# Other slots for three steps of the experts' pipeline beside a layer-0 attention

**Profile.** How to read it: one execution, slowest core, us unless ns; L and a number is a source line. 1 busy time by engine, 2 the same in 40 slices (tenths; PEclk the granted TensorE clock), 3 DMA queues, 4 the chain that set the end, 5 groups by cost and what they waited for, 6 DMA issues and landing times.

```text
span 916.7 us, 17565 instructions
## 1 busy us (share of the span) xinstructions
PE 774.0 (84%) x5680; PEld 681.7 (74%) x5681; DVE 527.9 (58%) x1520; ACT 339.0 (37%) x757; POOL 406.7 (44%) x407
## 2 busy tenths in 40 slices
PE   4999987999998899779778875398898899899990
PEld 2676755886888799666777774378898888899990
DVE  5456658745654653366743748867456556734443
ACT  2424523452444333244354343344464442122221
POOL 3002130105426364475524762445247566466652
PEclk9999998999999999899999998599999999999996
DMA  8000012003225454841323455214246566887755
GB/s 303 1 1 1 1 46 64 7 25 87 88 65 164 137 172 118 265 138 39 87 67 110 142 144 167 75 61 134 69 139 197 170 213 187 269 264 223 241 159 143
DMA packets 89820, 114.19 MB, mean 125 GB/s; under 512 B 10896, under 2 KB 64016, under 8 KB 89360
## 3 DMA queue, kind: packets, MB, share of 16 engines
q1 hardware_dynamic: 79760, 92.75, 33.1%
q0 software_dynamic: 9984, 20.47, 8.2%
HBM read 96.66 MB, written 16.52 MB: 123 GB/s over the span
## 4 chain that ended last, share of the span: by engine, by line
PE 60%; DVE 16%; DMA 7%; POOL 6%; ACT 5%; issue 4%; SPq 1%; DVEq 0%; POOLq 0%; ACTq 0%
PE PS L801 18%; PE PS L793 8%; PE PS L919 6%; PE PS L895 5%; PE PS L908 3%; PE PS L866 3%; PE PS L932 3%; POOL home L660 2%; PE PS L968 2%; DMA tile_x<-rows,token_at 2%; POOL rstd L673 2%; DMA home<-tile_y,home_at 2%; DVE X L1791 2%; POOL tile_x L642 2%; DMA normedT<-home 1%
## 5 line engine op out<-in xcount | busy, mean ns | idle before, releaser
L801 PE MATMUL PS<-tile_xT,weights_mem 128*128 128x128 f32 x2184 | 292.9, 281 | 23.0 <-DVE hidT L1459 10.1
L801 PEld LDWEIGHTS PS<-tile_xT,weights_mem 128*128 128x128 f32 x2184 | 273.7, 196 | 33.0 <-issue 18.1
L660 POOL DMA_INDIRECT home<-tile_y,home_at x156 | 158.0, 1013 | 235.6 <-ACT tile_y L1206 185.2
L642 POOL DMA_INDIRECT tile_x<-rows,token_at x156 | 155.7, 998 | 119.1 <-DVE home_at L1636 53.2
L793 PE MATMUL PS<-expert_mem,hidT 128*128 x1092 | 152.5, 280 | 2.7 <-issue 1.2
L1459 DVE TENSOR_TENSOR hidT<-act_g,PS 128x512 f32<-128x512 f32 (+1 forms) x140 | 87.1, 622 | 109.0 <-PE PS L801 79.9
L793 PEld LDWEIGHTS PS<-expert_mem,hidT 128*128 128x128 f32 x1092 | 136.6, 194 | 6.7 <-issue 5.3
L1217 ACT ACTIVATE act_g<-PS 128x512 f32<-128x512 f32 (+1 forms) x140 | 76.9, 549 | 173.1 <-PE PS L801 171.8
L1206 ACT ACTIVATE tile_y<-PS 128x128 f32<-128x128 f32 x117 | 32.5, 278 | 112.4 <-PE PS L793 112.1
L1206 ACT ACTIVATE attention_mem<-PS 128x512 f32<-128x512 f32 (+4 forms) x62 | 38.0, 622 | 84.9 <-PE PS L908 49.5
L895 PE MATMUL PS<-attention_mem 128*128 128x512 f32 x128 | 63.2, 620 | 4.0 <-ACT attention_mem L1206 4.0
(11 more groups left out here) (245 smaller groups left out, 1070.0 us busy)
## 6 DMA issues: line engine op xcount, KB each, us to landing
weights_mem<-in_wg SPq DMA_DIRECT2D x78, 256.0 KB
weights_mem<-in_wu SPq DMA_DIRECT2D x78, 256.0 KB
weights_mem<-in_wg SPq DMA_DIRECT2D x78, 176.0 KB
weights_mem<-in_wu SPq DMA_DIRECT2D x78, 176.0 KB
rows<-routed SPq DMA_DIRECT2D x4, 1024.0 KB
normedT<-home SPq DMA_DIRECT2D x16, 256.0 KB, 4.1
routed<-home SPq DMA_DIRECT2D x16, 256.0 KB, 5.2
tile_x<-rows,token_at POOLq DMA_INDIRECT x156
```

The costliest lines, as they stand in the source:

```text
L642: pool.indirect_dma_start(tile_x[:, t % X_BUFS, :], None, rows[l][g], bass.IndirectOffsetOnAxis(ap=token_at[:, n % 2, t:t + 1], axis=0)).t ...
L660: pool.indirect_dma_start(home[l][g], bass.IndirectOffsetOnAxis(ap=home_at[:, n % 2, t:t + 1], axis=0), tile_y[:, t % Y_BUFS, :], None).th ...
L801: mm = nc.tensor.matmul(bank(tile_banks(alone, c % 2)[m], j * P, (j + 1) * P), weights_mem[:, c % W_BUFS, m, j * P:(j + 1) * P], tile_xT[: ...
```

**Starting point.**

| | us |
|---|---|
| median of 3 runs | 919.69 |
| lowest and highest | 918.72, 927.67 |
| the profiled execution's own time | 918.72 |
| its span in the trace | 916.7 |

**Task.**

```python
x = x + attention0(layernorm(x))      # q, k with rotary; softmax(q k^T / sqrt(128)) v, then wo
n = layernorm(x)
logits = n @ gate_w                   # 8 experts
top_v, top_i = top_k(logits, 2)
top_p = softmax(top_v)
x = x + sum_over_chosen(top_p * (silu(n @ Wg[e]) * (n @ Wu[e])) @ Wd[e]) + (silu(n @ Sg) * (n @ Su)) @ Sd
```

**Modification.** The place behind the first scores (`0s`, `1s`) is taken out of every engine's program. Its step in batch 0 (the third routing step) goes to `0b0`, its step in batch 1 to `1a1`; the step at `1v` goes to `1qk1`, ahead of the value products. The sums are as before, so that all other steps stay where they are.

```diff
--- before.py
+++ after.py
@@ -83,8 +83,8 @@
 
 STEPS = {
     (0, 0): {
-        "0qk0": 1, "0qk1": 1, "0s": 1, "0b0": 1, "0a1": 2, "0b1": 1, "0b2": 1, "0a3": 1, "0b3": 1, "0a4": 1, "0b4": 1, "0a5": 1, "0b5": 1,
-        "0b6": 1, "0a7": 2, "0b7": 1, "1qk1": 1, "1v": 1, "1s": 1, "1a0": 1, "1b0": 1, "1a1": 1, "1b2": 1, "1b3": 1, "1a5": 1, "1b5": 1, "1b6": 1,
+        "0qk0": 1, "0qk1": 1, "0b0": 2, "0a1": 2, "0b1": 1, "0b2": 1, "0a3": 1, "0b3": 1, "0a4": 1, "0b4": 1, "0a5": 1, "0b5": 1,
+        "0b6": 1, "0a7": 2, "0b7": 1, "1qk1": 2, "1a0": 1, "1b0": 1, "1a1": 2, "1b2": 1, "1b3": 1, "1a5": 1, "1b5": 1, "1b6": 1,
         "1a7": 1, "1b7": 2, "routing0": 1, "routing1": 2, "routing2": 1, "routing4": 1, "routing5": 1, "routing6": 3, "routing7": 4,
         "routing8": 3, "routing9": 3, "routing10": 3, "routing11": 3, "routing12": 3, "routing13": 1,
     },
@@ -583,7 +583,7 @@
                 for bb in range(GB):
                     for hf in range(HALF):
                         tiles(f"{bb}qk{hf}")
-                    tiles(f"{bb}v", f"{bb}s")
+                    tiles(f"{bb}v")
                     for t in range(TILES_PER_BATCH):
                         tiles(f"{bb}a{t}", f"{bb}b{t}")
 
@@ -940,7 +940,6 @@
                         mm.then_inc(vo_ready, 1)
                 tiles(f"{bb}v")
                 scores(b, 0, alone)
-                tiles(f"{bb}s")
                 for t in range(TILES_PER_BATCH):
                     if alone:
                         if t + 1 < TILES_PER_BATCH:
```

**Forecast.** TensorE was taken to set the pace where a step stands in each slot, VectorE to lead in batch 0 until 152. 919.7 + 3.6 + 1.8 = 925.1 us; predicted 925.5, range 920.5 to 931.

**After the run.** New time over old: 1.0112, so slower.

| | before | changed |
|---|---|---|
| median of 6 runs each, us | 921.68 | 932.74 |
| lowest and highest | 918.72, 927.67 | 927.64, 938.17 |
| the profiled execution's own time | 918.72 | 928.47 |
| its span in the trace | 916.7 | 926.5 |
| mean granted clock of the profiled execution | 0.951 | 0.950 |

The ratio is 1.0112, with a 95% interval of 1.0066 to 1.016. One run of the variant with 20 matmuls (939.21 us) fell in a slower state and is left out of its median and means. All runs of the changed kernel lie above the median of before, and both kernels vary by several us from run to run.

The account below looks back on a forecast made before the run.

Parts of the forecast that it names:

- the mechanism: Slots behind both batches' first scores: emptied, they expose row maximum and exponential, some 2.5 us with hand-overs; no work is added.
- the clock term: Batch 0's emptied slot: TensorE's idle time can keep its granted clock low for the matmuls behind, 2 to 4 us.
- Batch 0: forecast 3.6 us: Routing steps 2 and 3 follow each other on VectorE, whose next copy comes at about 148.1 instead of 144.03.
- Batch 1: forecast 1.8 us: Slot behind the first scores emptied, its step costing 2.1 later: 1.0 us lost; uncovered copies of value products: 0.8 more.
- The exposed copy of the values: Batch 1, behind the value products: the moved step had covered their copies to SBUF; 0.8 us more.
- Two steps in a row: Places that now hold two steps: they have their buffers, so nothing was added to the sum.
- The base: Whole kernel before the change: 919.7 us, to which the forecast added its losses.
- The rival: Batch 0's VectorE-bound stretch: router matmuls there keep TensorE's clock full, some 5 us back, 919.5 us; no separate chance given.

**Why the prediction was wrong: the mechanism held, the clock term was too small.**

The forecast was 925.5 us, 920.5 to 931, with "within 1%" the likeliest; the kernel took 932.74 us, 1.1% over the 921.68 of before. The changed kernel was run in two series, with one trace in each.

**Main cause.** A slot is a place in the attention where a step of the experts' pipeline can stand. The slots behind the first scores of both batches were covered by a step, and are empty now. TensorE stands still for 2.56 us in each, the time of row maximum and exponential, and the steps cost their own time elsewhere. At full clock this is 3.0 us in batch 0 and 2.2 us in batch 1, and low clock behind the emptied slots adds to it: 1.6 us in the first trace of the changed kernel, 4.1 in the second. With batch 0's move alone the kernel took 927.72 us, with batch 1's alone 925.29, against 921.64: 6.1 and 3.65 us, together about the 9.7 that the changed kernel lost in the same series (931.35).

**Batch 0: forecast 3.6 us, measured 3.0.** The step was that VectorE would pick the first and the second expert in a row and reach its next copy at 148.1 instead of 144.03. It reached it at 150.35 in a trace that ran 2.8 us late, so at 147.6. With the third routing step put one slot later, so that the picks are apart again and only the slot is empty, 2.4 of the 3.0 us remain: the exposed latency is the larger part.

**Batch 1: forecast 1.8 us, measured 2.2 at full clock.** The exposed copy of the values was forecast at 0.8 us and took 0.78; the slot at 2.5 and took 2.56. Two steps in a row were thought to cost nothing, and cost under 0.1 us a pair: in each of the two places the pair took its two times 2.1 us. Most of the rest is an overlap that the sum left out: with a step behind them, the value products and the scores had it start 0.16 us before their own end by the trace, and where TensorE now waits for another engine this is gone, in two places.

**The step that failed: "the clock may add to it ... 2 to 4 us" was left out of the centre.** The medians differ by 11.1 us, and by 9.7 in the second series. Of this the forecast had 5.4 us for the two batches, met with 5.2 at full clock. The clock's term stood in that sum at nothing, and measured 1.6 and 4.1 us behind the two slots alone. Behind batch 1's idle slot the clock fell to the lower level in both traces, and the same transposes and scores took 1.6 and 1.7 us more; with 10 matmuls in the slot, whose result nobody reads, it stayed at 1.00 and nothing was lost to it. The forecast looked for this at batch 0 alone. There it was right in kind and in size: in one of the two traces the clock stayed at 0.50 through the slot, and the first tile came 2.4 us later than in the other, where none fell behind the slot.

The two pairs of traces add up. The first one of the changed kernel is 9.8 us longer than that of before: 2.8 at the start, 5.7 in the two batches, 1.3 in the remainder. The second is 13.6 us longer: 0.1, 8.3 and 5.2. In the batches, 5.2 us at full clock and the 1.6 and 4.1 behind the slots would be 6.8 and 9.3; they are 1.1 less because the trace of before lost 1.1 us to a low spell of its own in batch 0. The remainder does the same work. Over all eight traces it took 636.7 to 645.2 us, some 0.38 us more for each us of low clock in it. In before and in the two traces of the changed kernel it took 636.7, 638.0 and 641.9 us, at a granted clock of 0.94, 0.94 and 0.93.

Over the whole kernel, call 2 x (1 - mean granted clock) x span a run's low-clock time. In 23 runs of before its mean was 95.5 us, and the span grew by 0.36 us for each us of it (by 0.19 in 21 runs on another chip); two sets of 7 and 6 runs of the changed kernel had 104 and 101. Their 7 us more, the spells behind the two slots among them, are worth 2.5 us of the 9.1 that the mean spans differ by. Fitted to an equal 95 us, before has a span of 920.0 and both changed sets 926.7. That is 6.7 us, 1.5 more than the traces show at full clock. The same fit leaves 1.6 us over with batch 0's move alone and 2.0 with batch 1's, and what this leftover is stays open. Low clock further on isn't the main part of the loss: with the third routing step one slot later both slots are empty too, the low-clock time was 94 us, that of before on the same chip, and the kernel was 6.3 us slower than before. Whether the emptied slots raise it at all beyond themselves wasn't settled: the 10 matmuls that filled both brought it to 98 us and the time to 930.25, within the spread of the changed kernel.

The Trainium skill (TensorE: Matmul & The Clock Gate, Terms) puts the penalty of throttled time at that time times (1 - K/N), half of it at this level. Over the whole span the runs show 0.36 on one chip and 0.19 on the other, less than half. One reason shows in the first trace of the changed kernel: an attention product of batch 0 took 3.65 us instead of 1.97 while VectorE led without a gap, and nothing was lost. The measurement decides.

**The base.** The forecast added to 919.7 us, the median of three runs. 23 and 21 later runs gave 921.6 and 922.1, so 2 us of the miss are the base's.

**The rival** was that TensorE would keep its full clock in batch 0's stretch bound by VectorE, and give back 5 us. It did not come: in that stretch the clock fell in the first trace of the changed kernel too, on the product just named. Behind the second tile that trace is 1.1 us shorter than before (granted clock 1.00 over 52 us, and 0.94 before), but the change did not bring this: with batch 1's moves alone, batch 0 as before, the same stretch also took 52.0 us.

**What to carry to other kernels.**

In an attention pipelined like this one, the slot behind the first tile's scores is the place where it has nothing of its own to run under row maximum and exponential. A piece of independent work belongs there first. Removing it leaves the slot's whole latency open (2.56 us here, where 1.46 were open beside the step in batch 1), while the work still costs its time elsewhere. A forecast near 1% on a kernel whose runs vary by 10 us should take its base from more than three runs, and put the clock's share behind every idle slot it opens into the centre of the sum, not into the margin.

**What the runs showed of the hardware.**

The granted clock's low spells don't lie at the same work from run to run. Before the change has had any effect, the first eight projections took 7.13 us in the trace of before and 9.53 in the changed kernel's first:

```profile
16.22 7.13 PE L932 MATMUL PS<-normedT,par_sb 128*128 128x512 f32 x16 [0.69 <-ACT normedT L1206]
```

```profile
16.62 9.53 PE L932 MATMUL PS<-normedT,par_sb 128*128 128x512 f32 x16 [0.69 <-ACT normedT L1205]
```

They are the same instructions, and in the changed kernel's second trace they took 7.13 us as well. In the slow case the first 4.9 us hold 6 of the 16 and the next 4.7 us the others, so the clock seems to rise in their midst; the granted clock reads 1.00 throughout and does not show it. This makes 2.4 of the 2.8 us by which the trace runs late. The two traces of the changed kernel also differ over batch 0, from the end of the first attention to the second tile's addition (granted clock 0.91 and 0.84):

```profile
118.60:158.20 39.60, 30.23 (x149) 20.46 (x147) 25.39 (x76) 11.20 (x20) 6.91 (x6) 0.91 0.09 27
```

```profile
115.90:157.90 42.00, 32.71 (x149) 21.62 (x147) 25.34 (x76) 11.20 (x20) 6.90 (x6) 0.84 0.09 25
```

The same 149 matmul instructions were busy for 30.23 and 32.71 us. The Trainium skill (TensorE: Matmul & The Clock Gate, Part 1) says that the gate's monitor runs freely and isn't reset at a kernel's start, so that the ramp varies between runs of one kernel; the changed kernel's two traces, with 9.53 and 7.13 us, agree.

Low clock often follows an idle slot of 2.56 us, and not always. Eight such slots stand empty in the traces; behind six of them the second tile's scores took 2.59 to 3.53 us, and behind the other two 1.88: batch 0 in the first trace of the changed kernel, and batch 1 with its moves alone. Behind the eight slots that held a step or matmuls it was 1.88 each time. What decides between an idle slot with low clock and one without, no run here shows.
